# Rotary attention inside a four-layer kernel: queries and keys projected straight into turned form, and two handovers reordered

**Profiler page.** How to read it: one execution, slowest core, us unless ns; L and a number is a source line. 1 busy time by engine, 2 the same in 40 slices (tenths; PEclk the granted TensorE clock), 3 DMA queues, 4 the chain that set the end, 5 groups by cost and what they waited for, 6 DMA issues and landing times.

```text
span 1370.9 us, 25068 instructions
## 1 busy us (share of the span) xinstructions
PE 1191.7 (87%) x5472; PEld 729.6 (53%) x5473; DVE 795.2 (58%) x2868; ACT 512.1 (37%) x1765; POOL 689.1 (50%) x567
## 2 busy tenths in 40 slices
PE   4997897999549947999999999999998549999992
PEld 2443554666424433566666666666666325555551
DVE  5988544344368873767777777777765313333332
ACT  3000230333210001766666666666666113333330
POOL 5873233355446721545556665555666224544541
PEclk9999798899859977999999999999999669999996
DMA  8346023566673320000000000000000445555557
GB/s 271 109 132 228 33 81 119 106 99 99 133 244 115 96 61 10 1 5 21 20 20 20 20 20 20 20 20 20 20 22 33 151 111 86 90 87 88 87 88 210
DMA packets 100483, 110.27 MB, mean 80 GB/s; under 512 B 9312, under 2 KB 96224, under 8 KB 100192
## 3 DMA queue, kind: packets, MB, share of 16 engines
q1 hardware_dynamic: 77792, 79.54, 19.2%
q0 software_dynamic: 21216, 28.93, 12.7%
q10 hardware_dynamic: 1440, 1.40, 0.4%
HBM read 65.69 MB, written 48.34 MB: 83 GB/s over the span
## 4 chain that ended last, share of the span: by engine, by line
PE 82%; DMA 4%; DVE 4%; issue 4%; ACT 2%; SPq 2%; POOL 1%; POOLq 0%; DVEq 0%; ACTq 0%
PE PS L1079 14%; PE PS L1140 12%; PE PS L946 8%; PE PS L1196 8%; PE PS L1115 7%; PE PS L1185 5%; PE PS L1163 5%; PE PS L945 4%; PE PS L1173 4%; PE PS L1149 3%; PE PS L1046 3%; PE PS L1071 2%; PE PS L1088 2%; PE PS L1034 1%; DMA SCR<-stream 1%
## 5 line engine op out<-in xcount | busy, mean ns | idle before, releaser
L653 POOL DMA_INDIRECT stream<-SCR,row_tokens x114 | 177.1, 1553 | 206.3 <-ACT SCR L812 156.7
L1079 PE MATMUL PS<-WREG,SCR 128*128 x472 | 208.8, 565 | 8.2 <-issue 3.5
L825 ACT ACTIVATE SCR<-SCR 128x128 f32<-128x128 f32 x512 | 198.1, 391 | 2.8 <-DVE SCR L1622 2.8
L1140 PE MATMUL PS<-WREG,SCR 128*128 128x512 f32 x384 | 184.4, 612 | 0.5 <-ACT SCR L818 0.5
L692 POOL TENSOR_TENSOR SCR<-SCR 128x512 f32<-128x512 f32 x128 | 136.3, 1084 | 51.3 <-DVE SCR L1634 51.2
L636 POOL DMA_INDIRECT rows_by_expert<-SCR,POS x96 | 96.0, 1000 | 130.7 <-DVE POS L1432 97.3
L1555 DVE COPY SCR<-PS 128x256 f32<-128x256 f32 (+1 forms) x116 | 49.1, 423 | 175.9 <-PE PS L1088 173.0
L684 POOL TENSOR_TENSOR SCR<-SCR 128x512 f32<-128x512 f32 x64 | 81.4, 1273 | 91.3 <-DVE SCR L1606 91.1
L1079 PEld LDWEIGHTS PS<-WREG,SCR 128*128 128x128 f32 x472 | 81.4, 192 | 81.9 <-issue 65.3
L1622 DVE CUSTOM_DVE_ANT_0 SCR<-PS,SCR 128x128 f32<-128x128 f32 x512 | 112.9, 284 | 13.1 <-PE PS L1163 12.8
L1115 PE MATMUL PS<-WREG,SCR 128*128 (+1 forms) x456 | 117.4, 380 | 0.0
(11 more groups left out here) (183 smaller groups left out, 2062.1 us busy)
## 6 DMA issues: line engine op xcount, KB each, us to landing
SCR<-rows_by_expert SPq DMA_DIRECT2D x120, 136.5 KB, 2.1
WREG<-in_w SPq DMA_DIRECT2D x32, 256.0 KB, 2.9
WREG<-in_gu SPq DMA_DIRECT2D x16, 352.0 KB
stream<-zrow SPq DMA_DIRECT2D x2, 2176.0 KB, 12.2
WOR<-toeplitz SPq DMA_DIRECT2D x32, 128.0 KB, 2.1
X<-stream SPq DMA_DIRECT2D x8, 512.0 KB, 7.0
SCR<-stream SPq DMA_DIRECT2D x8, 512.0 KB, 7.9
WREG<-in_w SPq DMA_DIRECT2D x2, 2048.0 KB, 11.8
```

The source lines that it names most:

```text
L653: g.indirect_dma_start(out=acc[n][u][:, :], out_offset=bass.IndirectOffsetOnAxis(ap=ids[u][:], axis=0), in_=yt[u], in_offset=None, compute ...
L825: ins = a.activation(s, s, ACT.Exp, bias=nbias[i % 2][:, par, q:q + 1], scale=-1.0, accum_out=rs[i % 2][:, par, q:q + 1])
L1079: ins = mm(PS[:, 2 + u, 0:2 * inter], xTt[u][:, k, :], up[:, k, ds(e, 1), :].rearrange("p e j -> p (e j)"), start=(k == 0), stop=(k == 1))
L1140: ins = mm(PS[:, 2 if c in (0, 4) else 3, :], hT[:, k, :], w[:, k, :], start=(k == 0), stop=(k == 1))
```

**Timings so far.**

| what | value |
|---|---|
| median of three runs | 1378.07 us (1376.67 to 1379.87) |
| the profiled execution | 1372.48 us, span 1370.9 us |
| TensorE busy | 1191.7 us (87%) |
| VectorE, ScalarE, GpSimd busy | 795.2, 512.1, 689.1 us |
| share of the chain that ended last | PE 82%, DMA 4%, DVE 4%, issue 4% |
| busy from 600 to 960 us (attention, steady): PE, DVE, ACT, POOL | 359.14, 258.39, 228.93, 213.40 us |
| busy from 380 to 530 us (second passage and handover): PE, DVE | 111.37, 108.75 us |

**Computes.**

```python
x = x + conv_mix(layernorm(x), ctx, ctx)          # 16 convolution heads, 8x8 products per head
x = x + moe_0(layernorm(x))                       # 16 experts, top 2, and a shared expert
x = x + conv_mix(ctx, ctx, layernorm(x))          # the second passage
# then, on layernorm(x), with B = 16, S = 128, D = 256:
h = rms(x, ln_w)
q = (h @ wq).reshape(B, S, 32, 64)
k = (h @ wk).reshape(B, S, 8, 64)
v = (h @ wv).reshape(B, S, 8, 64)
q, k = q * cos + rot(q) * sin, k * cos + rot(k) * sin     # rot: [-second half, first half] of each head
scores = einsum('bqhd,bkhd->bhqk', q, repeat(k, 4)) / 8    # causal
o = einsum('bhqk,bkhd->bqhd', softmax(scores), repeat(v, 4))
x = x + o @ wo
x = x + moe_1(rms(x, ff_ln_w))                    # 16 experts, top 4
```

**Patch.** The projections of queries and keys now hold 128x128 blocks of the weight matrix as stationary weights and stream the 128 columns of `hT`, so that a chunk comes out with the head dimension on partitions. The rotation then works in that form: two full-width VectorE products (cosine, and sine already carrying the sign), four transfers per chunk, of 32 partitions each, from `Bt` to `Bs` within SBUF that exchange the halves of each head, and GpSimd additions that write `qT` and `kT`. The transposes `q_t`, their PSUM copies and `k_t` are gone. The values keep the old form. The sync engine issues the transfers, 20 per batch.

Around the second passage: the first four Toeplitz loads are issued during `moe(0)`, the first two products on GpSimd stand ahead of `root(2)`, the attention tables are loaded during the passage to places that are free by then, the mask is made ahead of it, the first batch's normalization stands inside the closing loop of the passage, TensorE starts the first projection after five of its eight additions (the order of the PSUM banks is changed for that), and in the first batch one more chunk may be projected ahead of the rotation. The diff leaves out moved allocations, renumbered waits and unchanged lines.

```diff
...
@@ -353,6 +360,12 @@
+        def first_batch(p):
+            return isinstance(p, int) and p == 0
+        def q_bank(p, c):
+            return 2 if c in (0, 4) or first_batch(p) and c == 2 else 3
...
@@ -399,12 +412,15 @@
-            def mix(n):
+            def first_toeplitz(n):
                 sp.wait_ge(toe_out[n], 16)
+            def mix(n):
                 if n == 0:
+                    first_toeplitz(0)
                     sp.dma_start(GT0, blocks(gate_t)).then_inc(ws_in, 16)
@@ -413,6 +429,10 @@
                     sp.dma_start(WV, blocks(wv)).then_inc(wr_in, 16)
+                    sp.dma_start(cos_s, cos).then_inc(d_in, 16)
+                    sp.dma_start(sin_s, sin).then_inc(d_in, 16)
+                    sp.dma_start(lnw_s, lnw.partition_broadcast(P)).then_inc(d_in, 16)
+                    sp.dma_start(fflnw_s, fflnw.partition_broadcast(P)).then_inc(d_in, 16)
                 def one_expert(e):
@@ -439,6 +459,15 @@
+            def swap_halves(p):
+                for n in range(5):
+                    sp.wait_ge(rope_taken, p * 5 + (n + 1))
+                    for j in range(4):
+                        k = j ^ 1
+                        sp.dma_start((Bs[n % 2] if n else KBs)[32 * j:32 * j + 32], Bt[n % 2][32 * k:32 * k + 32])\
+                            .then_inc(swapped[n % 2], 16)
@@ -503,7 +532,7 @@
             padding(sp, 0, 0, 6, pad_in[0])
-            moe(0, 12, lambda: (stream_out0(2), stream_out0(3)))
+            moe(0, 12, lambda: (stream_out0(2), stream_out0(3), first_toeplitz(1)))
@@ -514,18 +543,18 @@
-            sp.wait_ge(x_done, 16)
-            sp.dma_start(cos_s, cos).then_inc(d_in, 16)
-            sp.dma_start(sin_s, sin).then_inc(d_in, 16)
-            sp.dma_start(lnw_s, lnw.partition_broadcast(P)).then_inc(d_in, 16)
-            sp.dma_start(fflnw_s, fflnw.partition_broadcast(P)).then_inc(d_in, 16)
+            sp.wait_ge(x_done, 8 + 1)
+            swap_halves(0)
             sp.dma_start(WO, wo.rearrange("(t p) n -> p t n", p=P)).then_inc(wo_in, 16)
-            with sp.Fori(0, NB - 1) as b:
-                stream_out1(b)
+            swap_halves(1)
+            with sp.Fori(2, NB) as p:
+                swap_halves(p)
+                stream_out1(p - 2)
                 sp.dma_start(W2[:, k], w2[:, k * P:(k + 1) * P, :].rearrange("e p j -> p e j")).then_inc(w2_in, 16)
+            stream_out1(NB - 2)
             stream_out1(NB - 1)
@@ -622,6 +651,8 @@
                 products(1, 1)
+                if n == 1:
+                    root(2)
                 with pool.Fori(1, MH // 2) as i:
@@ -675,15 +706,13 @@
-                if n == 0:
-                    need(pool, td_full, turned(p, 1, -1))
                 pool.wait_ge(rope_taken, p * 5 + (n + 1))
-                if n:
-                    q = Qr[:, (n - 1) * 512:n * 512]
-                    g.tensor_tensor(q, q, Bt[n % 2], ALU.add).then_inc(rp_ready, 1)
-                else:
-                    g.tensor_tensor(Kr, KA, Bt[0], ALU.add).then_inc(rp_ready, 1)
+                pool.wait_ge(swapped[n % 2], p * (128 if n % 2 else 192) + 64 * (n // 2 + 1))
+                need(pool, s_full, p * 8 + (2 * n - 8))
+                k = slice((n - 1) * P, n * P)
+                g.tensor_tensor(kT[:, n - 1, :], KA[:, k], KBs[:, k], ALU.add)
+                g.tensor_tensor(qT[:, 4 * (n - 1):4 * n, :].rearrange("p r q -> p (r q)"), At[n % 2], Bs[n % 2],
+                                ALU.add).then_inc(rp_ready, 1)
@@ -698,13 +727,11 @@
             moe(0)
-            root(2)
-            mix(1)
-            pool.wait_ge(x_done, 16)
             g.memset(maskneg, 0.0).then_inc(consts, 1)
                             pattern=[[-1, P]], channel_multiplier=1).then_inc(consts, 1)
+            mix(1)
             root(3)
@@ -720,10 +747,10 @@
                         root1(b - 1)
-                    if i == 0 and there(b + 1):
-                        rope(b + 1, 0)
-                    if there(b + 1):
-                        rope(b + 1, i + 1)
+                    if i == 0 and there(b):
+                        rope(b, 4)
+                    if i and there(b + 1):
+                        rope(b + 1, i)
                     if there(b):
@@ -832,13 +859,8 @@
             def p_t(b, i):
-                act.wait_ge(ta_full, turned(b, 2 * i + 2))
+                act.wait_ge(ta_full, turned(b, i + 1))
                 a.copy(PT[0], PS[:, 4, :].rearrange("p (r q) -> p r q", r=4)).then_inc(ta_taken, 1)
-            def q_t(b, i):
-                c = (i - 1) % 4
-                act.wait_ge(ta_full, turned(b, 2 * i + 1))
-                a.copy(qT[:, 4 * c:4 * c + 4, :], PS[:, 4, :].rearrange("p (r q) -> p r q", r=4)).then_inc(ta_taken, 1)
...
@@ -869,8 +891,6 @@
                         o_t(b, i)
-                    if there(coming):
-                        q_t(b, i)
                     if i == 0 and there(b - 2):
...
@@ -1134,27 +1154,25 @@
                 else:
-                    pe.wait_ge(rope_taken, p * 5 + (c if c < 4 else 4))
-                w = WK if c == 0 else WV if c == 5 else WQ[:, :, (c - 1) * 512:c * 512]
-                for k in range(2):
-                    ins = mm(PS[:, 2 if c in (0, 4) else 3, :], hT[:, k, :], w[:, k, :], start=(k == 0), stop=(k == 1))
+                    pe.wait_ge(rope_taken, p * 5 + (c if c < 4 else 4) - (1 if first_batch(p) and c < 4 else 0))
+                if first_batch(p) and c == 4:
+                    pe.wait_ge(rope_taken, 3)
+                bank = PS[:, q_bank(p, c), :]
+                if c == 5:
+                    for k in range(2):
+                        ins = mm(bank, hT[:, k, :], WV[:, k, :], start=(k == 0), stop=(k == 1))
+                else:
+                    w = WK if c == 0 else WQ[:, :, (c - 1) * 512:c * 512]
+                    for j in range(4):
+                        for k in range(2):
+                            ins = mm(bank[:, j * P:(j + 1) * P], w[:, k, j * P:(j + 1) * P], hT[:, k, :],
+                                     start=(k == 0), stop=(k == 1))
                 ins.then_inc(proj_full, 1)
-            def q_t(b, i, p):
-                c = (i - 1) % 4
-                pe.wait_ge(rp_ready, p * 5 + (c + 2))
-                need(pe, ta_taken, turned(b, 2 * i))
-                need(pe, td_taken, turned(b, 2 * i))
-                for q in range(4):
-                    ins = tr(PS[:, 4, q * P:(q + 1) * P], Qr[:, (4 * c + q) * P:(4 * c + q + 1) * P], ident[:])
-                ins.then_inc(ta_full, 1)
-                tr(PS[:, 5, 0:P], Kr[:, c * P:(c + 1) * P], ident[:]).then_inc(td_full, 1)
-                v = turned(b, 2 * i + 3, -1) if i < 3 else turned(b, 1)
-                pe.wait_ge(ta_taken, v)
-                pe.wait_ge(td_taken, v)
+                pe.wait_ge(rp_ready, b * 4 + (i + 1))
...
@@ -1215,7 +1233,7 @@
             mix(1)
-            pe.wait_ge(x_done, 16)
+            pe.wait_ge(x_done, 8 + 5)
             pe.wait_ge(wr_in, 48)
@@ -1224,14 +1242,14 @@
                     before = b if i > 1 else b - 1
+                    if isinstance(b, int) and b == 0 and i == 0:
+                        pe.wait_ge(x_done, 16)
                     if there(b):
                         pv(b, i)
-                    if there(coming):
-                        q_t(b, i, coming)
                     if i == 0 and there(b + 1):
...
@@ -1381,13 +1399,17 @@
                         xp = X[:, 2 * p:2 * p + 2, :].rearrange("p b l -> p (b l)")
-                        v.tensor_tensor(xp, xp, PS[:, p, :], ALU.add).then_inc(x_done, 1)
+                        v.tensor_tensor(xp, xp, PS[:, X_BANK[n][p], :], ALU.add).then_inc(x_done, 1)
                     if p:
                         ln_roots(2 * n + 1, 0, 4)
+                    if p == 5 and n:
+                        ch.link(v.memset(mcum[:, 0, :], 0.0))
+                        dve.wait_ge(d_in, 64)
+                        front(0, 0)
                 ahead()
@@ -1593,24 +1615,14 @@
-                need(dve, rp_ready, p * 5 + (n - 1 if n > 1 else 0))
-                bank = PS[:, 2 if n in (0, 4) else 3, :]
-                ps = bank.rearrange("p (h a d) -> p h a d", h=8, a=2)
-                dst = (Qr[:, (n - 1) * 512:n * 512] if n else KA).rearrange("p (h d) -> p h d", h=8)
-                bt = Bt[n % 2].rearrange("p (h a d) -> p h a d", h=8, a=2)
-                H2 = HD // 2
-                v.tensor_tensor(dst, bank.rearrange("p (h d) -> p h d", h=8),
-                                cos_s.unsqueeze(1).to_broadcast([P, 8, HD]), ALU.mult)
-                v.tensor_tensor(bt[:, :, 0, :], ps[:, :, 1, :],
-                                sin_s[:, 0:H2].unsqueeze(1).to_broadcast([P, 8, H2]), ALU.mult)
-                v.tensor_tensor(bt[:, :, 1, :], ps[:, :, 0, :],
-                                sin_s[:, H2:HD].unsqueeze(1).to_broadcast([P, 8, H2]), ALU.mult)\
-                    .then_inc(rope_taken, 1)
-            def k_t(b, i):
```

(51 more changed lines are left out.)

**Forecast.** The prediction took TensorE as the limit in steady attention, busy 359.14 of 360 us. Its sum was 1378 - 42 (transposes) + 5 (loads) - 10 (second passage) - 22 (lead-in) = 1309 us, range 1285 to 1345.

**Outcome.** The edit saved 2.4% of the run time.

The kernel with the change takes 1344.83 us (median of four, 1344.15 to 1346.67) against 1377.83 us before (1376.67 to 1379.87, four runs): a ratio of 0.9761, 95% interval 0.9744 to 0.9778. That is 33 us faster, where 69 were forecast.

The account below looks back on a forecast made before the run.

Parts of the forecast that it names:

- 42 less 5: Steady attention, sixteen batches: 42 us gained by removing the query and key transposes, less 5 us charged for extra weight loads.
- the transposes' 0.70 us a stage all come off: TensorE, steady attention: removing five transposes per chunk saves 0.70 us, 4 x 0.70 x 16 batches = 45 us, taken as 42.
- the loads hide almost wholly: TensorE projections: fourfold weight loads hide behind sixteen 128-column passes, 0.107 us each by columns; 5 us charged over the kernel.
- the exchange costs latency, not TensorE time: Steady attention: transfers exchanging halves add no TensorE time, as rotated chunks are needed about a stage later; no us charged.
- over a quarter of the stage free: Steady attention: VectorE, GpSimd and ScalarE each have over a quarter of the stage free, supporting the exchange's costing only latency.
- the second passage gives 10 us: Second passage: with products ahead of the root, the turns can begin about 12 us earlier; 10 us counted.
- the lead-in gives 22 us: Lead-in: starting about 8 us earlier and dropping the round trip, six chunks at about 3.5 us each, saves some 22 us.

**Why the change gave 33 us and not 69.**

The main cause of the gain is the change's work on the path: TensorE, busy 359.14 of 360 us in steady attention, lost twenty transposes a batch, and the passage and lead-in ahead of it got shorter: in the two traces the twelve middle batches gave 12.1 us, the passage 11.0 us and the lead-in 15.2 us. With the old handovers put back and the new attention kept, the kernel took 0.9845 of the time before (0.9806 to 0.9884), against 0.9761 with both: the handovers are worth 0.84% of the kernel, some 12 us, give or take 6. The forecast named these places rightly. Its direction held and its size was about double. The largest part of the gap lies in the steady batches: 2.3 us a batch were forecast (42 less 5, over sixteen), 1.16 came. For the twelve measured batches that is 12.1 us in place of 28.

**Forecast: the transposes' 0.70 us a stage all come off.** This step failed. The records went, but about 0.2 us of each stage was not theirs: whatever follows the product of the probabilities with the values pays it. Behind that product a projected chunk took 1.98 us and behind another chunk 1.78 us; the chunk of values, with unchanged instructions, went from 1.72 to 1.91 us; the first ranking product from 0.13 to 0.33 us. With the projections put back to 512 columns the chunk in that place still took 1.91 us, elsewhere 1.73 us. Four such places a batch take back about 0.8 of the 2.80 us. The traces show what the place costs: a weight load that nothing hides. Elsewhere a chunk's first load starts before the work ahead of it is done, 0.43 us ahead of its own pass behind another chunk; behind that product it starts together with its pass, in all 45 cases between 600 and 960 us. In the kernel before, the first transpose paid this load (43 of 43 cases): five transposes at 0.109 us each would be 0.55 us, not 0.70. Why no load runs ahead there was not tested; the product's own weights are 64 columns wide, those behind it 128.

**Forecast: the loads hide almost wholly.** This held inside a chunk and where one chunk follows another, and failed for the one load behind the product with the values. Sixteen passes of 128 columns with a load each took 1.78 us where they follow another chunk, 0.111 us a pass, against 1.72 us for four wide ones; putting the wide ones back shortened the batch by 0.20 us, or 3 us over sixteen batches, where 5 were charged. The load's own record, 197 ns, is not the price of a pass. The Trainium skill says in "TensorE: Matmul & The Clock Gate", "Step-by-step: what each phase is for", that a weight load can be pulled ahead of running matmuls if it targets the background weight buffer or row groups that do not conflict; the 0.111 us a pass agrees with loads pulled ahead, and the load behind the product with the values was not.

**Forecast: the exchange costs latency, not TensorE time.** This step failed. In steady attention TensorE got a new wait of 0.61 us a batch (before 0.08), for the copies of the probabilities. In the trace two things on VectorE ahead of its copy run late: its rotation waits for GpSimd's addition of the last chunk, and its row product (the previous batch's x scaled for the experts, all operands in SBUF) takes 2.98 us beside GpSimd's operations, 0.99 us before. Taking away either alone did not help: with the row product moved ahead of GpSimd's normalizations it took 1.06 us and the batch still 32.36 us. Leaving out the transfers alone made the batch longer, 33.50 us, as GpSimd's operations closed up and the row product took 4.61 us; leaving them out with the row product moved gave 32.19 us. So with the row product moved the transfers hold 0.17 us a batch. The forecast's "over a quarter of the stage free" was true of the sums of busy time and said nothing of the order in which GpSimd does its work. What holds the 0.43 us of wait that is left then was not removed: GpSimd's additions ahead of its normalizations were not tried.

**Forecast: the second passage gives 10 us.** The size held: it went from 119.1 to 108.1 us, and was 118.0 us with the old handovers put back. The way there was a little other than forecast: the transposes of the normalized batches, counted from the return of x, began 8.7 us earlier (25.5 us, before 34.2) and not 12, and the rest came behind them.

**Forecast: the lead-in gives 22 us: an earlier start of about 8 us, and no round trip through VectorE and GpSimd for each chunk.** It gave 15.2 us (119.7 to 104.5 us). The earlier start came: the first projection began 16.5 us behind the convolutions, before 24.7 us. The second half failed: from the first projection to the third batch's logits the kernel took 88.0 us, before 95.1 us, 7 us where about 14 were forecast. The round trip was replaced by another, through the transfers: the chain there holds a transfer of 2.03 us between VectorE and GpSimd, after issues of about 0.6 us each. With the transfers left out this stretch took 77.5 us, and 75.8 us with the row product moved as well; with the row product moved alone it took 88.8 us.

**Left over.** The forecast took the stretches ahead of the passage and behind the batches as unchanged; the two profiles differ there by +5.5 and +7.1 us. Ahead of the passage, runs of the same code differ by as much (x returned between 371.1 and 377.1 us in six runs). Behind, 2.5 us lie in the last three batches of attention (78.8 us before, 81.3 after, and 78.6 with the row product moved). The other 4.5 us lie in the last expert part, 282.0 us before and 286.5 after; two more runs with the change's code there took 283.9 and 282.8 us, so these are not shown to belong to the change.

**What to carry to other kernels.**

Before counting an instruction's whole time as a saving, look at what will stand in its place: a cost of the place, here the 0.2 us of an unhidden weight load behind the product with the values, passes to the successor. A latency moved off an engine that is the limit is free only if the in-order queues it passes through have slack at that point; read the order of operations, not the share of busy time. And when VectorE works on SBUF operands alone, look at what GpSimd runs beside it: exchanging two neighbouring VectorE steps was worth 1.31 us a batch in the kernel without the exchange and nothing a batch in the kernel with it.

**What the runs showed of the hardware.**

VectorE's row product, whose operands all lie in SBUF, did not get through between GpSimd's additions and normalizations; it ended 0.28 us after GpSimd's run of operations: 2.98 us (713.25 to 716.23) beside a run that ended at 715.95, 4.60 us beside one that ended at 743.97. VectorE's rotations, which read PSUM, stayed at 0.68 to 0.69 us throughout. The Trainium skill, "SBUF — State Buffer", "SBUF: two separate sides", says that a VectorE operation with two SBUF inputs and a GpSimd operation that reads SBUF exclude each other for a whole instruction. The traces agree that one blocks, but here it stayed blocked over several GpSimd instructions; in the kernel before, where the product took 0.99 us (702.95 to 703.94), it ended 0.29 us after the end of a single GpSimd operation (703.65), with the next one already on record.

On TensorE a weight load ran ahead of its pass where the weights kept their shape, and not behind the product with narrower ones. Between 600 and 960 us of the kernel after, in 135 changes from one group of 128x128 weights to another, the next group's first load started 28 to 999 ns ahead of its pass. In the 45 changes from the product with 128x64 weights to 128x128 it started within 2 ns of its pass, and the first chunk there took 0.2 us longer.

A 64 KB transfer within SBUF landed 2.0 us after issue, the median of 320.
